# The third layer's four experts, moved tile by tile into the message loop that computes their gates

## The chip, the cores and the metric

The kernel runs on one core of a Trainium2 chip. The metric is the device time of one launch in microseconds (us). A core has five engines, each with an instruction queue of its own that is worked off in order: TensorE (PE, with its weight loads shown apart as PEld), VectorE (DVE), ScalarE (ACT), GpSimd (POOL) and SyncE (SP). They are ordered against each other by semaphores alone.

## The reference, cut to what matters

The kernel is a network of four layers on 16384 tokens of 128 channels (128 tiles of 128 tokens). The change lies in the second half of the layer with index 2: a mixture of four experts whose gates come from a graph attention over 524288 edges and one loop for each node. The experts' outputs don't depend on the attention; only their gates do.

```python
e = leaky_relu(a_src[src] + a_dst[dst], 0.2)        # 4 heads, one score an edge and head
ee = exp(e - e_max[dst])
alpha = ee / (segment_sum(ee, dst) + 1e-16)
agg = segment_sum(h[src] * alpha[:, :, None], dst) + b_gat
scores = layernorm(agg).reshape(M, HEADS, NUM_EXPERTS).mean(1)
topk_s, topk_i = top_k(scores, 2)
w = softmax(topk_s)
for ei in range(4):
    g = where(topk_i == ei, w, 0.0).sum(-1)
    hh = gelu(x @ W1[ei] + b1[ei])                  # 128 -> 256
    out = out + g[..., None] * (hh @ W2[ei] + b2[ei])   # 256 -> 128
```

## The kernel before, in words

The tokens lie in SBUF for the whole kernel (`s.x`, shown in the trace as x_resident, a row a token); `s.xt` holds their normalised form turned, channels on the partitions. Stages follow each other, each in blocks of its own; at the start of most stands `load_all` (L414), in which SP issues the stage's loads one after the other and waits for all of them.

An early stage, `edge_sort` (L1973), sorts the edges by destination and packs them into columns of 128 edges, so that a column belongs to one block of 128 destination nodes. It leaves three tables in HBM: `edge_source` (128 x 4256 words of 32 bits, an edge's source node), `edge_local` (128 x 4256 in bf16, its place in the block) and `block_map` (a column's block, and at the end the number of pairs of turns that are needed). In its sort, 13 bursts of 32 transposes (L2093) turn the keys.

`layer2_ffn` (L2407) then runs five parts in a row: `attention_terms` (normalises the tokens, stores the table of 16 values and 4 scores a node, makes `at_dst`, the destination's scores), `gather_messages` (the message loop), `attention_scores` (L2518: divides, normalises), `gates_top_two` (L353), and the expert stage: loads of the weights, then `experts` (L242). That works in 32 groups of four tiles: for each expert TensorE makes two products up, ScalarE two Gelus of 512 columns, TensorE products down (and one more that adds the bias, through `pick`, L297), and VectorE adds the result to the tokens, scaled by the gate (L321, four tiles one after the other).

The message loop, `gather_messages` (L2240), works in turns of eight columns of 128 edges, two turns (k = 0 and 1) a pair. In a turn n:

- VectorE copies the turn's source numbers (`sources`, L2319); marks each edge's place among its block's 128 nodes, eight 128x128 matrices of zeros and ones (`marked`, L2323); adds the source's to the destination's scores, in four small steps of which the last is "shifted" (`scores`, L2330 to L2337); multiplies the gathered values by the Exp (`messages`, L2342); and adds eight products to the sums of their blocks, one after the other (`summed`, L2356).
- GpSimd issues eight indirect gathers of 128 table rows each (L2301).
- TensorE turns the eight marks (`turned`, L2383), multiplies the turned marks by the destination's scores (`at_destinations`, L2393) and the marks by the messages (`out`, L2401).
- ScalarE copies the turned marks to SBUF (`hot_turned`, L2370) and takes the Exp of the shifted scores (L2365).

The order of the parts on each queue is written out in `turns_with_edges` (L2224): each part has a lag, and a round of the loop runs, for k = 0 and then 1, the parts in the listed order, each for its own earlier turn. VectorE's list is sources (lag 0), marked (1), scores (2), messages (2), summed (3); TensorE's is turned (1), out (2), at_destinations (1); ScalarE's is exp (2), hot_turned (1); GpSimd has its gathers alone. The number of pairs depends on the edges, so the loop has a fixed bound of 266 rounds (4256 / 16) and a branch in each:

```python
with engine.Fori(first // 2, most) as pair:
    with engine.If(pair < needed):
        for k in range(2):
            for lag, part in parts:
                part(2 * pair + (k - lag), (k - lag) % 2)
```

Here 137 pairs are needed for the gathers and 138 for the other engines (GpSimd's 2192 gathers are 137 x 16); the rounds that are left only branch.

Of the kernel before, what the change touches and what calls it, by code (L numbers as in the profile page):

```python
# [7 lines left out]
I32 = mybir.dt.int32  # L8
ALU = mybir.AluOpType
# [5 lines left out]
P = 128  # L15
# [1952 lines left out]
BATCH = 8  # L1968
# [4 lines left out]
def edge_sort(nc, s, t):  # L1973
# [15 lines left out]
    s.edge_source = nc.dram_tensor("edge_source", (P, SORTED), I32).ap()  # L1989
# [3 lines left out]
    with ExitStack() as stack:  # L1993
# [109 lines left out]
        with ExitStack() as inner:  # L2103
# [18 lines left out]
            local = mi.sbuf("edge_local_sb", [P, SORTED], BF16)  # L2122
            again, placed, stored, kept, mapped, spread, out_ready, ids, counted = (
                mi.sem(f"edge_{n}") for n in ("again", "placed", "stored", "kept", "mapped", "spread", "out_ready", "ids", "counted"))
            fetched = s.own_semaphores(1)[0]
            with nc.Block() as block:
# [23 lines left out]
                def _(sp):  # L2150
# [13 lines left out]
                    sp.dma_start(s.edge_source, source_id[:]).then_inc(kept, 16)  # L2164
# [4 lines left out]
                def _(v):  # L2169
# [48 lines left out]
                    c(v.tensor_scalar(node[:, 0:MAIN], extras, NODE_BITS, 2 * NODES - 1, ALU.arith_shift_right, ALU.bitwise_and))  # L2218
                    v.wait_ge(spread, 64)
# [20 lines left out]
def gather_messages(nc, s, tag, block_of, table, at_dst, sums, heads, width):  # L2240
# [6 lines left out]
    HALF = BATCH // 2  # L2247
    with ExitStack() as stack:
        m = Memory(nc, stack)
        from_node = m.sbuf(f"{tag}_from_node", [P, SORTED], I32)  # L2250
# [11 lines left out]
        ps_dst = [m.psum(f"{tag}_ps_dst{k}") for k in range(2)]  # L2262
# [3 lines left out]
        def gathering(engine):  # L2266

            return engine.value_load(block_of[0:1, SORTED:SORTED + 1], min_val=2, max_val=PAIRS - 1), PAIRS - 1
# [5 lines left out]
        def two_blocks(engine, n, j):  # L2274

            word = engine.value_load(block_of[0:1, bass.ds(BATCH * n + j, 1)], min_val=0, max_val=NODE_BLOCKS ** 2 - 1)
# [13 lines left out]
        load_all(nc, [(from_node[:], s.edge_source), (local[:], s.edge_local), (block_of[:], s.block_map)], loaded)  # L2290
        with nc.Block() as block:
# [15 lines left out]
            def _(v):  # L2307
# [3 lines left out]
                even, odd = block_of[0:1, 0:SORTED:2], block_of[0:1, 1:SORTED:2]  # L2311
                v.scalar_tensor_tensor(even, odd, float(NODE_BLOCKS), even, ALU.mult, ALU.add).then_inc(packed, 1)
                v.wait_ge(packed, 1)
# [12 lines left out]
                def scores(n, k):  # L2326
                    at = ps_dst[k][:, 0:2 * BATCH * heads].rearrange("p (j a h) -> p j a h", a=2, h=heads)
# [1050 lines left out]
```

## Time and profile before

| | |
|---|---|
| median of 3 runs | 18815.44 us (18810.73 to 18820.16) |
| profiled execution, its own time | 18809.72 us |
| its span, first to last instruction | 18808.0 us |
| TensorE busy | 13712.1 us (73%) |
| TensorE's weight loads | 10517.2 us (56%) |
| VectorE busy | 11138.4 us (59%) |
| ScalarE busy | 6442.7 us (34%) |
| GpSimd busy | 8666.8 us (46%) |
| mean granted clock of TensorE | 0.790 |
| message loop, first to last gather issue | 6888.4 to 9660.1 us |
| expert stage, its first load to the next stage's | 9849.07 to 10622.82 us |

The profile is of one execution, taken by the hardware. Its engines' shares are means over all stages; the message loop and the expert stage are a seventh and a twenty-fifth of the span, so what happens in them is read from views cut to their stretches. The chain of waits that ended last names for the whole span PE 13%, POOL 12% and DVE 6% of it, mostly lines of the last layer. A granted clock of 1.00 is 2.4 GHz, 0.50 is 1.2 GHz. A matrix product in f32 is recorded as two passes (so 8 products show as x16), a transpose as one. "issue" as the releaser of an idle stretch means that the profile shows nothing that the engine waited for; a name with q behind it (SPq, PEq) is an engine's sequencer, which issues transfers and takes branches.

### The profile page before, as it was taken

The page shows a single profiled execution, that of the slowest core. Times are in us where ns is not written, and L with a number is a line of the kernel's source. Part 1 is how long each engine was busy: PE and PEld are TensorE (multiplying, and loading weights), DVE is VectorE, ACT ScalarE, POOL GpSimd, SP SyncE. Part 2 cuts the span into 40 slices and gives each one's busy share as a digit, 9 for nine tenths or more (in the row PEclk, how much of TensorE's full clock was granted, in tenths as well). Part 3 has the DMA queues.
Part 4 walks back from the last instruction along what each step waited for, and adds up shares of the span by engine and source line. Part 5 has one row for each costly group of instructions (what it writes and reads, how often), then busy time and mean ns, then how long its engine had stood idle before and what let it go on. Part 6 is the DMA issues. An engine that isn't in the chain of part 4 may idle for free. (4 is left out here: it accounts for less than half of the span.)

```text
span 18808.0 us, 250824 instructions
## 1 busy us (share of the span) xinstructions
PE 13712.1 (73%) x67438; PEld 10517.2 (56%) x67439; DVE 11138.4 (59%) x25053; ACT 6442.7 (34%) x10413; POOL 8666.8 (46%) x9155
## 2 busy tenths in 40 slices
PE   0176258034478878888859888888888888889987
PEld 0164123012145558888856566666666666666765
DVE  8932223352477753333331367877888877888876
ACT  0010112032233221111102325555555555555554
POOL 0000220502200027777740047777777777777776
PEclk9555579556799965555559899999999999999998
DMA  0041211111100011111100065555555555555554
GB/s 27 1 67 24 62 50 50 36 50 38 43 10 12 11 16 8 8 8 8 8 7 0 32 144 80 81 80 81 81 81 81 80 82 81 81 81 81 81 80 82
DMA packets 1383960, 946.94 MB, mean 50 GB/s; under 512 B 746581, under 2 KB 1260933, under 8 KB 1381763
## 3 DMA queue, kind: packets, MB, share of 16 engines
q0 software_dynamic: 291360, 475.56, 17.3%
q1 hardware_dynamic: 1091364, 454.62, 13.3%
q8 instruction: 361, 5.91, 0.2%
q10 hardware_dynamic: 576, 8.39, 0.1%
q14 instruction: 299, 2.45, 0.1%
HBM read 770.51 MB, written 167.85 MB: 50 GB/s over the span
## 5 line engine op out<-in xcount | busy, mean ns | idle before, releaser
L2792 PE MATMUL l3c_ps_set<-l3c_table,x_turned 128*128 (+1 forms) x24576 | 6244.7, 412 | 270.0 <-DVE x_turned L2915 133.2
L2792 PEld LDWEIGHTS l3c_ps_set<-l3c_table,x_turned 128*128 128x128 f32 x24576 | 4692.6, 193 | 1698.0 <-issue 262.2
L2825 POOL DMA_INDIRECT l3c_taps<-l3c_quads,l3c_entry_at x3456 | 3274.8, 948 | 1053.0 <-issue 1012.5
L2825 POOL DMA_INDIRECT x_turned<-l3c_quads,l3c_entry_at x2688 | 2542.8, 946 | 832.3 <-issue 791.2
L2301 POOL DMA_INDIRECT l2m_taken<-l2f_table,l2m_source x2192 | 2069.4, 944 | 707.5 <-issue 703.2
L2915 DVE TENSOR_TENSOR x_turned<-l3c_ps_set,x_turned 128x288 f32<-128x288 f32 x3072 | 1381.4, 454 | 744.5 <-PE l3c_ps_set L2792 643.6
L2759 ACT ACTIVATE x_turned<-x_turned 128x1536 f32<-128x1536 f32 x1024 | 1521.3, 1486 | 32.5
L2756 ACT ACTIVATE x_turned<-x_turned,l3c_slab_row 128x384 f32<-128x384 f32 x2048 | 1087.9, 605 | 613.7 <-DMA x_turned<-l3c_heights 549.6
L2756 ACT ACTIVATE x_turned<-l3c_spread,l3c_slab_row 128x384 f32<-128x384 f32 x2048 | 1090.7, 604 | 565.8 <-PE l3c_ps_set L2792 558.0
L2356 DVE TENSOR_TENSOR l2f_sums<-l2f_sums,l2m_ps_out 128x20 f32 x2184 | 381.5, 175 | 1038.7 <-DVE l2f_sums L2356 840.6
L2393 PE MATMUL l2m_ps_dst<-l2f_at_dst,l2m_hot_t 128*128 x4400 | 979.7, 361 | 2.1 <-ACT l2m_hot_t L2370 2.0
L2393 PEld LDWEIGHTS l2m_ps_dst<-l2f_at_dst,l2m_hot_t 128*128 128x128 f32 x4400 | 971.7, 333 | 2.7 <-issue 2.6
L2401 PEld LDWEIGHTS l2m_ps_out<-l2m_message,l2m_hot 128*128 128x128 f32 x4384 | 969.1, 333 | 0.0
L2401 PE MATMUL l2m_ps_out<-l2m_message,l2m_hot 128*128 128x20 f32 x4384 | 942.9, 372 | 0.0
L2383 PE MATMUL l2m_ps_turn<-ident,l2m_hot 128*128 128x128 f32 x2200 | 540.9, 427 | 459.3 <-DVE l2m_hot L2323 459.3
L2944 DVE TENSOR_REDUCE x_turned<-l3c_taps 128x32 f32<-128x1152 f32 x384 | 817.4, 2129 | 0.0
L2365 ACT ACTIVATE l2m_message<-l2m_shifted 128x32 f32<-128x32 f32 x274 | 63.0, 230 | 2131.4 <-DVE l2m_shifted L2337 2131.4
L2079 DVE TENSOR_TENSOR x_turned<-x_turned 128x2048 f32<-128x2048 f32 (+1 forms) x442 | 745.0, 1736 | 6.7 <-ACT x_turned L2101 1.1
L2921 DVE TENSOR_REDUCE x_turned<-x_turned 128x32 f32<-128x2592 f32 x256 | 730.7, 2854 | 8.8
L2937 DVE TENSOR_TENSOR l3c_taps<-l3c_taps,l3c_ps_corner 128x1152 f32<-128x1152 f32 x384 | 517.3, 1347 | 365.4 <-DMA l3c_taps<-l3c_quads,l3c_entry_at 363.8
L2383 PEld LDWEIGHTS l2m_ps_turn<-ident,l2m_hot 128*128 128x128 f32 x2200 | 431.6, 224 | 484.5 <-issue 261.6
L2944 DVE TENSOR_REDUCE x_turned<-x_turned 128x32 f32<-128x1152 f32 (+1 forms) x384 | 655.1, 1706 | 0.0
(647 smaller groups left out, 19449.9 us busy)
## 6 DMA issues: line engine op xcount, KB each, us to landing
x_turned<-l3c_heights SPq DMA_DIRECT2D x512, 192.0 KB
l3c_spread<-l3c_heights SPq DMA_DIRECT2D x512, 192.0 KB
l3c_taps<-l3c_quads,l3c_entry_at POOLq DMA_INDIRECT x3456
l3c_quads<-l3p_corners SPq DMA_DIRECT2D x256, 192.0 KB, 3.5
x_turned<-l3c_quads,l3c_entry_at POOLq DMA_INDIRECT x2688
l2m_taken<-l2f_table,l2m_source POOLq DMA_INDIRECT x2192, 2.6
s_mix<-in_L_conv_weights SPq DMA_DIRECT2D x64, 512.0 KB, 10.0
l_slots<-l0z_empty SPq DMA_DIRECT2D x1, 18432.0 KB, 66.5
```

The lines of the kernel that those rows point to most:

```text
L2079: last = v.tensor_tensor(view(target)[:, half, :, :], low, high, pick)
L2301: q.indirect_dma_start(taken[:, k, j, :], None, table, bass.IndirectOffsetOnAxis(ap=source[:, k, j:j + 1], axis=0)).then_inc(gathered[k], 16)
L2383: last = p.transpose(ps_turn[j // HALF][:, (j % HALF) * P:(j % HALF + 1) * P], hot[:, k, j, :], s.ident[:])
L2393: last = p.matmul(ps_dst[k][:, 2 * heads * j:2 * heads * (j + 1)], hot_t[:, k, j, :], at_dst[:, bass.ds(b, 1), :].rearrange("p b r -> p (b ...
L2401: last = p.matmul(ps_out[k][:, j * ROW:(j + 1) * ROW], hot[:, k, j, :], message[:, k, j, :], start=True, stop=True)
L2756: last = a.activation(hats[:, m % 2, j, :], spread[m % 2], ACT.Abs, bias=slab_row[:, j:j + 1])
L2759: act_hat.did(a.activation(hats[:, m % 2, :, :], hats[:, m % 2, :, :], ACT.Relu, bias=1.0, scale=-1.0), f"hat{m}")
L2792: last = p.matmul(ps_set[number % BANKS][:, 0:WIDE], hats[:, m % 2, j, i * P:(i + 1) * P], values, start=(j == 0), stop=(j == SLABS - 1))
L2825: q.indirect_dma_start(taps[g][:, j - gathered[g].start, :], None, quads, bass.IndirectOffsetOnAxis(ap=entry_at[:, k, j:j + 1], axis=0)).t ...
L2915: mix.did(v.tensor_tensor(prods[:, number % K, :, :], values, across, ALU.mult), f"wide{number}")
L2921: mix.did(v.tensor_reduce(sampled[:, k % 2, g * CV:(g + 1) * CV], prods.rearrange("p n c x -> p c n x"), AX_XY, ALU.add), f"dense{g}")
L2944: mix.did(v.tensor_reduce(sampled[:, k % 2, (DENSE + g) * CV:(DENSE + g + 1) * CV], pixels.rearrange("p q c -> p c q"), AX, ALU.add), f"su ...
```

## The change

The experts' computation leaves its stage. Inside the message loop, at the end of a pair of turns, each engine gets an extra step for one tile of tokens: TensorE the eight products down of this tile and the eight products up of the next one, ScalarE the eight Gelus (128 columns each) of the next one, VectorE the addition of the bias to the four experts' outputs (128x512), which at the same time brings them from PSUM to SBUF, and SP the store of these 128x512 values to HBM. The extra step stands behind a second branch, `pair < 3 + 127`, beside the first one. Tile 0's products up and Gelus stand ahead of the loop, tile 127's products down and its addition behind it. The weights are loaded with the loop's tables. A new stage, `combine`, stands where the experts stood: SP loads the stored outputs by tile into a ring of eight, and VectorE adds them to the tokens, scaled by the gates, in fours.

Beside that, the source numbers become 16 bits wide (`edge_source` is stored from a copy made in the sort), the block map is loaded as two halves, even and odd columns, word by word, that VectorE packs into one table of half the length (the odd half lands in buffers that the loop uses later), and the destination products of the two turns share one bank (`ps_dst`; `at_destinations` now waits for turn n - 1's "shifted", where it waited for turn n - 2's).

```diff
-def turns_with_edges(engine, pairs, parts):
+def turns_with_edges(engine, pairs, parts, ahead=None, first=None):
     lags = max(lag for lag, _ in parts)
-    first = 2 + lags + lags % 2 if lags else 2
+    first = first or (2 + lags + lags % 2 if lags else 2)
...
                 for lag, part in parts:
                     part(2 * pair + (k - lag), (k - lag) % 2)
+        if ahead:
+            with engine.If(pair < first // 2 + TILES - 1):
+                ahead(engine.bass.s_assert_within(pair - first // 2, 0, TILES - 2, ...))

+class ExpertsAhead:
...
+        self.hidden = m.sbuf(f"{tag}_hidden", [P, n_exp, self.chunks, P])
+        self.done = m.sbuf(f"{tag}_done", [P, n_exp * C])
+        self.ps = [m.psum(f"{tag}_ps{half}") for half in range(2)]
...
+        def up(tile, half):
+            if half == 0:
+                self.vec.need(p, "biased", tile - 1)
+            hold(p, self.s)
+            for i, e, n in self.of_half(half):
+                last = p.matmul(self.ps[half][:, i * P:(i + 1) * P], self.w1[:, e, n * P:(n + 1) * P], self.s.xt[:, bass.ds(P * tile, P)], start=True, stop=True)
+            self.pe.did(last, f"up{half}")
+        def down(tile):
+            self.act.need(p, "gelu0", tile)
+            for e in range(self.n_exp):
+                for n in range(self.chunks):
+                    last = p.matmul(self.ps[0][:, e * C:(e + 1) * C], self.hidden[:, e, n, :], self.w2[:, e, n, :], start=(n == 0), stop=(n == self.chunks - 1))
+            self.pe.did(last, "down")
...
+        def gelu(tile):
+            for half in (1, 0):
+                self.pe.need(a, f"up{half}", tile)
+                for i, e, n in self.of_half(half):
+                    last = a.activation(self.hidden[:, e, n, :], self.ps[half][:, i * P:(i + 1) * P], ACT.Gelu, bias=self.b1[:, e, n:n + 1])
+                self.act.did(last, f"gelu{half}")
...
+        def add_bias(tile):
+            self.pe.need(v, "down", tile)
+            v.wait_ge(self.stored, 16 * tile + 1)
+            self.vec.did(v.tensor_tensor(self.done[:], self.ps[0][:], self.b2[:].rearrange("p e c -> p (e c)"), ALU.add), "biased")
...
+    def on_sync(self, sp):
+        with sp.Fori(0, TILES) as tile:
+            self.vec.need(sp, "biased", tile)
+            hold(sp, self.s)
+            sp.dma_start(self.store[...], self.done[:]).then_inc(self.stored, 16)

 def gather_messages(...):
-        from_node = m.sbuf(f"{tag}_from_node", [P, SORTED], I32)
+        from_node = m.sbuf(f"{tag}_from_node", [P, SORTED], I16)
...
-        ps_dst = [m.psum(f"{tag}_ps_dst{k}") for k in range(2)]
+        ps_dst = m.psum(f"{tag}_ps_dst")
...
-        load_all(nc, [(from_node[:], s.edge_source), (local[:], s.edge_local), (block_of[:], s.block_map)], loaded)
+        load_all(nc, [(from_node[:], s.edge_source), (local[:], s.edge_local), (block_of[:, 0:WORDS], pairs[:, :, 0]),
+                      (odd_a[:, 0:CUT], pairs[:, 0:CUT, 1]), (odd_b[:, 0:WORDS - CUT], pairs[:, CUT:WORDS, 1]),
+                      (block_of[:, WORDS:WORDS + 1], s.block_map[:, SORTED:SORTED + 1])] + ahead.loads, loaded)
...
-                turns_with_edges(v, computing(v), [(0, sources), (1, marked), (2, scores), (2, messages), (3, summed)])
+                add_bias = ahead.on_vector(v)
+                turns_with_edges(v, computing(v), [(0, sources), (1, marked), (2, scores), (2, messages), (3, summed)], add_bias, FIRST_TURNS)
+                add_bias(TILES - 1)
...
-                turns_with_edges(a, computing(a), [(2, exp), (1, hot_turned)])
+                gelu = ahead.on_scalar(a)
+                gelu(0)
+                turns_with_edges(a, computing(a), [(2, exp), (1, hot_turned)], lambda tile: gelu(tile + 1), FIRST_TURNS)
...
-                    weigh.need(p, "shifted", n - 2)
+                    weigh.need(p, "shifted", n - 1)
...
-                turns_with_edges(p, computing(p), [(1, turned), (2, out), (1, at_destinations)])
+                def down_and_next_up(tile):
+                    down(tile)
+                    up(tile + 1, 1)
+                    up(tile + 1, 0)
+                up(0, 1)
+                up(0, 0)
+                turns_with_edges(p, computing(p), [(1, turned), (2, out), (1, at_destinations)], down_and_next_up, FIRST_TURNS)
+                down(TILES - 1)

 def layer2_ffn(nc, s, t):
...
-        experts(nc, s, "l2e", gates, ...)
+        combine(nc, s, "l2c", gates, store)

+def combine(nc, s, tag, gates, store):
+    RING, SOME = 8, 4
...
+                def body(lap):
+                    for r in range(RING):
+                        if not isinstance(lap, int):
+                            vec.need(sp, f"sum{r // SOME}_{n_exp - 1}", lap - 1)
...
+                        sp.dma_start(ring[:, r, :, :].rearrange("p e c -> p (e c)"), source).then_inc(fetched[r], 16)
...
+                with v.Fori(0, LAPS) as lap:
+                    vec.did(v.tensor_copy(gate_tile[:], gates[:, bass.ds(RING * lap, RING), :]), "gate_tile")
+                    vec.need(v, "gate_tile", lap)
+                    for b in range(RING // SOME):
+                        some = range(SOME * b, SOME * (b + 1))
+                        for r in some:
+                            v.wait_ge(fetched[r], 16 * lap + 16)
+                        for e in range(n_exp):
+                            for r in some:
+                                last = v.scalar_tensor_tensor(rows, ring[:, r, e, :], gate_tile[:, r, e:e + 1], rows, ALU.mult, ALU.add)
+                            vec.did(last, f"sum{b}_{e}")
+                            vec.need(v, f"sum{b}_{e}", lap)
```

## Rows read from the trace of the kernel before

**Rows 1.** Windows: us, busy PE, PEld, DVE, ACT, POOL, granted clock, DMA share, GB/s.
```profile
6950.00:8000.00 1050.00, 891.76 (x4152) 882.22 (x4152) 387.53 (x1559) 136.78 (x312) 783.89 (x831) 0.50 0.15 8
9670.00:9795.00 125.00, 2.62 (x13) 2.53 (x12) 0.27 (x2) 0.00 (x0) 0.00 (x0) 0.50 0.00 0
```

**Rows 2.** The gathers' line, L2301: shortest, median, longest in ns; waits; landing.
```profile
L2301 POOL DMA_INDIRECT l2m_taken<-l2f_table,l2m_source x2192: 939/945/1047, 6888.4 to 9660.1; - x200
...
  issue: 703.2, 2191
...
DMA to landing us min/median/max: 2.2/2.6/3.4
```

**Rows 3.** Timeline of one pair: start, us, engine, line, operation, [idle before, releaser].
```profile
8012.05 0.17 DVE L2319 COPY l2m_source<-l2m_from_node 128x8 int32 x1 [2.15 <-DMA l2m_taken<-l2f_table,l2m_source]
...
8013.63 1.57 PEld L2383 LDWEIGHTS l2m_ps_turn<-ident,l2m_hot 128*128 128x128 f32 x8 [1.68 <-issue]
...
8014.08 0.19 DVE L2337 TENSOR_TENSOR l2m_shifted<-l2m_least,l2m_ps_dst 128x32 f32<-128x32 f32 x1
...
8014.38 0.23 ACT L2365 ACTIVATE l2m_message<-l2m_shifted 128x32 f32<-128x32 f32 x1 [7.84 <-DVE l2m_shifted L2337]
...
8015.64 1.08 ACT L2370 ACTIVATE l2m_hot_t<-l2m_ps_turn 128x512 f32<-128x512 f32 x2 [1.04 <-PE l2m_ps_turn L2383]
...
8020.03 0.17 DVE L2356 TENSOR_TENSOR l2f_sums<-l2f_sums,l2m_ps_out 128x20 f32 x1 [0.19 <-DVE l2f_sums L2356]
...
8021.97 0.17 DVE L2319 COPY l2m_source<-l2m_from_node 128x8 int32 x1 [1.76 <-DMA l2m_taken<-l2f_table,l2m_source]
8022.10 1.23 DVE L2323 TENSOR_TENSOR l2m_hot<-l2m_ps_lanes,l2m_local 128x1024 f32<-128x1024 f32 x1
...
8023.38 1.57 PEld L2383 LDWEIGHTS l2m_ps_turn<-ident,l2m_hot 128*128 128x128 f32 x8 [1.24 <-DVE l2m_hot L2323]
...
8028.35 3.53 PEld L2393 LDWEIGHTS l2m_ps_dst<-l2f_at_dst,l2m_hot_t 128*128 128x128 f32 x16
```

**Rows 4.** Timeline: VectorE's first instruction behind the message loop.
```profile
9800.46 0.43 DVE L2541 TENSOR_SCALAR l2n_inv<-l2f_sums 128x512 f32<-128x512 f32 x1 [130.00 <-PEq L416]
```

**Rows 5.** Timeline: start and end of the expert stage.
```profile
9849.07 0.93 SPq L421 DMA_DIRECT2D l2f_w<-in_L_ffn_W  x2
9850.05 3.47 SPq L421 DMA_DIRECT2D l2f_b<-in_L_ffn_b  x2
...
10620.61 1.13 DVE L321 SCALAR_TENSOR_TENSOR x_resident<-l2e_ps_y,l2e_gate_tile,x_resident 128x128 f32 x4 [3.09 <-PE l2e_ps_y L297]
...
10622.82 0.35 SPq L421 DMA_DIRECT2D l3c_v_w<-in_L_conv_v_w  x1
```

**Rows 6.** Timeline: an addition of 128x512 on VectorE that reads PSUM.
```profile
6850.52 0.69 DVE L2505 TENSOR_TENSOR l2f_at_dst<-l2a_node,l2a_ps 128x512 f32<-128x512 f32 x1 [0.75 <-PE l2a_ps L2486]
```

**Rows 7.** Timeline: ScalarE changes its table in another stage.
```profile
3917.32 1.28 ACT L1607 ACT_TABLE_LOAD   x1
3918.62 0.63 ACT L1607 ACTIVATE l1c_size<-l1c_size 64x512 f32<-64x512 f32 x1
```

**Rows 8.** Timeline of TensorE's weight loads: a burst of transposes in the edge sort.
```profile
553.82 5.97 PEld L2093 LDWEIGHTS edge_ps_turned<-ident,x_turned 128*128 128x128 f32 x32 [27.31 <-DVE x_turned L2079]
```

**Rows 9.** Windows of the same burst and behind it, columns as in rows 1.
```profile
553.00:558.90 5.90, 5.08 (x24) 5.08 (x25) 5.90 (x13) 2.05 (x2) 0.00 (x0) 0.50 0.00 0
559.00:562.30 3.30, 1.03 (x9) 0.79 (x8) 3.11 (x11) 1.94 (x2) 0.00 (x0) 1.00 0.00 0
```

**Rows 10.** Window of the kernel's first load, columns as in rows 1.
```profile
3.00:32.00 29.00, 0.00 (x0) 0.00 (x0) 0.00 (x0) 0.00 (x0) 0.00 (x0) 1.00 1.04 287
```

**Rows 11.** Timeline: the loads before the message loop, first issue and first work behind.
```profile
6872.33 0.33 SPq L421 DMA_DIRECT2D l2m_from_node<-edge_source  x1
...
6883.91 0.23 POOL L2294 IOTA l2m_hot_t<- 128x128 int32 x1 [934.73 <-SPq L2291]
```

**Rows 12.** Timeline: an operation on 4096 words in the edge sort.
```profile
966.76 4.71 DVE L2214 TENSOR_SCALAR edge_node<-x_turned 128x4096 int32<-128x4096 int32 x1
```

More of the change, by code:

```diff
@@ L2237, in turns_with_edges, with __init__, of_half, on_tensor @@
                     part(2 * pair + (k - lag), (k - lag) % 2)
-def gather_messages(nc, s, tag, block_of, table, at_dst, sums, heads, width):
+        if ahead:
+            assert most >= first // 2 + TILES - 1
+            with engine.If(pair < first // 2 + TILES - 1):
+                ahead(engine.bass.s_assert_within(pair - first // 2, 0, TILES - 2, skip_runtime_bounds_check_because="the branch bounds it"))
+class ExpertsAhead:
+    def __init__(self, nc, stack, s, tag, t, store):
+        m = Memory(nc, stack)
+        self.s, self.store = s, store
+        n_exp, _, hidden = t["L2_ffn_W1"].shape
+        self.n_exp, self.chunks = n_exp, hidden // P
+        self.w1 = m.sbuf(f"{tag}_w1", [C, n_exp, hidden])
+        self.w2 = m.sbuf(f"{tag}_w2", [P, n_exp, self.chunks, C])
+        self.b1 = m.sbuf(f"{tag}_b1", [P, n_exp, self.chunks])
+        self.b2 = m.sbuf(f"{tag}_b2", [P, n_exp, C])
+        self.hidden = m.sbuf(f"{tag}_hidden", [P, n_exp, self.chunks, P])
+        self.done = m.sbuf(f"{tag}_done", [P, n_exp * C])
+        self.ps = [m.psum(f"{tag}_ps{half}") for half in range(2)]
+        self.pe = Steps(m.sem(f"{tag}_pe"), ["up1", "up0", "down"])
+        self.act = Steps(m.sem(f"{tag}_act"), ["gelu1", "gelu0"])
+        self.vec = Steps(m.sem(f"{tag}_vec"), ["biased"])
+        self.stored = m.sem(f"{tag}_stored")
+        self.loads = [(self.w1[:], t["L2_ffn_W1"].rearrange("e c f -> c e f")),
+                      (self.w2[:], t["L2_ffn_W2"].rearrange("e (n f) c -> f e n c", f=P)),
+                      (self.b1[:], t["L2_ffn_b1"].rearrange("e (n f) -> f e n", f=P)),
+                      (self.b2[:].rearrange("p e c -> p (e c)"), t["L2_ffn_b2"].rearrange("e c -> (e c)").partition_broadcast(P))]
+    def of_half(self, half):
+        each = self.n_exp // 2
+        return [(i, half * each + i // self.chunks, i % self.chunks) for i in range(each * self.chunks)]
+    def on_tensor(self, p):
+        def up(tile, half):
[11 more added lines that the diff above has]
+            self.pe.did(last, "down")
+        return down, up
+    def on_scalar(self, a):
+        def gelu(tile):
[4 more added lines that the diff above has]
+                self.act.did(last, f"gelu{half}")
+        return gelu
+    def on_vector(self, v):
+        def add_bias(tile):
+            self.pe.need(v, "down", tile)
+            v.wait_ge(self.stored, 16 * tile + 1)
+            self.vec.did(v.tensor_tensor(self.done[:], self.ps[0][:], self.b2[:].rearrange("p e c -> p (e c)"), ALU.add), "biased")
+        return add_bias
+    def on_sync(self, sp):
+        sp.sem_inc(self.stored, 1)
+        with sp.Fori(0, TILES) as tile:
+            self.vec.need(sp, "biased", tile)
+            hold(sp, self.s)
+            sp.dma_start(self.store[bass.ds(tile, 1), :, :].rearrange("a p c -> (a p) c"), self.done[:]).then_inc(self.stored, 16)
+        sp.wait_ge(self.stored, 16 * TILES + 1)
@@ L2244, in gather_messages @@
+def gather_messages(nc, s, tag, block_of, table, at_dst, sums, heads, width, ahead):
     SORTED = s.edge_source.shape[1]
```

70 lines of the change are left out of this document (47 added, 23 removed).

## The prediction, made before any run of the changed kernel

> **What bounds the kernel now.** I read the granted clock by stretch first, then the message loop's gathers, then one pair of turns in order of time, then the start and end of the expert stage. In the stretch of the message loop [rows 1] the reader is to see TensorE busy 892 of 1050 us (85%) at a granted clock of 0.50, and GpSimd busy 75%. The busy share doesn't name the bound: GpSimd issues 2192 gathers, the first at 6888.4 and the last at 9660.1 us, each 0.945 us, with idle time put down to its own issue between them [rows 2]. That is 2771.7 / 2191 = 1.265 us a gather, 16 x 1.265 = 20.24 us a pair of turns, without a break. In the pair in order of time [rows 3] VectorE's turn runs from the copy of the sources at 8012.05 to the last sum at 8020.03 + 0.17, 8.15 us; then it waits 1.76 us for a landing gather. TensorE's turn (8 transposes, 8 products with the message, 8 with the destination) runs from 8023.38 to 8028.35 + 3.53 = 8031.88, 8.50 us for 40 recorded passes, 0.2125 us each, and then waits for VectorE's next marks. So the gathers set the pace, and both other engines have some 1.5 us to spare in a turn, some 3 in a pair. After the last edges come rounds of the loop that only branch: no engine works in the rest of the 125 us [rows 1], and VectorE idles for 130.00 us [rows 4].
>
> **What goes.** The expert stage, from its first load at 9849.07 to the next stage's first load at 10622.82 [rows 5]: -773.7 us.
>
> **What comes, part by part.**
> *The loop.* Behind each of the 127 pairs 3 to 129 (tiles 0 to 126) TensorE gets eight products down and eight up, ScalarE eight Gelus, VectorE one addition of 128x512, SP one store. A product in f32 is two recorded passes, so TensorE gets 16 + 16. Both engines' own work would fit. What decides is the order: VectorE's addition stands in its queue behind the pair's sums and waits for "down", which stands in TensorE's queue behind the pair's last turn. Behind the waiting addition stand the next pair's source copy, marks, scores and sums, and TensorE, GpSimd and ScalarE wait for those. So the second TensorE turn, the products down, and VectorE's next turn form one chain, where before they ran beside the gathers. It goes round so, from the end of "down":
> - to the start of the addition 0.44, as from the end of the transposes' weight loads at 8013.63 + 1.57 to ScalarE's copy at 8015.64 [rows 3];
> - the addition 0.69, as the 128x512 addition from PSUM [rows 6], with 0.1 for the branch: 0.8;
> - VectorE's first turn 8.15 [rows 3], and in it a table load. Exp and Gelu now alternate, and each change loads a table: 1.28 us, with the activation 0.02 behind it [rows 7]. The second load of the pair, for Gelu, falls where ScalarE idles; that for Exp stands between "shifted" (8014.08) and the Exp at 8014.38, which VectorE awaits: 1.30;
> - 0.1, then copy and marks of the second turn, 8021.97 to 8022.10 + 1.23: 1.36; 0.05 to the transposes;
> - TensorE's second turn 8.50, and "down" 16 x 0.2125 = 3.4.
>
> Sum 24.1. For the table, the Trainium skill (ScalarE: Activation LUTs, What ACT_TABLE_LOAD costs) has 1283 ns for the load and a drain of some 1380 ns for every change of set, which speaks against this change. The load agrees with the row; no such drain stands around it there. By the page the chain would be 1.38 longer, +175 us over 127 pairs.
>
> ScalarE can be late on top of this. It must finish the Gelus before that load. "Shifted" is there 0.44 + 0.8 + (8014.08 + 0.19 - 8012.05 = 2.22) = 3.46 after "down". A Gelu of 128 columns lies between the Exp of 32 (0.23 [rows 3]) and the activation of 512 (0.63 [rows 7]); I take 0.3, near the lower. If the products up run at half clock they end at 3.4, the Gelus at 3.4 + 0.44 + 1.2 = 5.0, 1.6 late. The clock may rise within the burst: "down", "up" and the next transposes are 40 passes of 128 columns with hardly a hole. The nearest rows are the edge sort's bursts of 32 transposes, 13 of them alike: in the one that begins at 553.82 the clock is 0.50 until 558.9 and 1.00 from 559 on [rows 8, 9]. A rise 5.15 us behind the start of the burst is 1.75 behind the end of "down"; the rest of "up" then takes 0.8 and not 1.65, and ScalarE is 0.75 late. With an earlier rise it is not late. I take 0.4, half of that: **24.5 us** a pair. The second turn and "down" I leave at half clock: they lie before the rise, and the loop alone never left 0.50. The loop: 127 x (24.5 - 20.24) = +541 us. Bounds of a pair: 20.24 (gathers) and 25.7 (24.1 + 1.6). Break-even, with all other terms below, is at 24.26.
>
> *The rounds that only branch.* 128 remain, 124 us, 0.97 each on TensorE's sequencer [rows 1, 4]. Each gets a second condition, so three branches where two were. Nothing to half a round more is the nearest reading, a full round the upper end; I take half, +62 us (0 to 124). Nothing hides it.
> *The new stage.* 512 additions scaled by a gate, four in 1.13 [rows 5], 0.05 between fours: 151 us on VectorE. Its 33.5 MB come at 287 GB/s, the rate of the kernel's first load [rows 10], in 117. The ring has eight tiles and refills by fours: 1.05 MB in 3.65, plus 2.6 to landing as for a gather [rows 2], is 6.25, against 4.9 of work on the other four. A lap of eight is 4.9 + 6.25 = 11.1; 16 laps and 6 for the first fill: +184 (157 on VectorE alone; 240 at half the rate).
> *The loads before the loop.* Now 6872.33 to 6883.91, 11.6 us [rows 11]. The block map now comes as 4256 single words. The two issues of the biases, one of them of 1024 such words, took 3.47 [rows 5]; 4256 words at that price are 14.4 us of issue at the most, and I take 12. With 0.93 + 3.47 for the issues of the weights that move here, 1 for the others and 3 until the last has landed that is 20, in which the transfers themselves lie: +9 (0 to 30).
> *The rest.* In the sort one copy of 4256 words, 4.9 by the 4.71 of 4096 [rows 12], less half the store, 1.1 MB, 3.8 us: +1. One more "down", addition and store behind the loop: 3.4 + 0.44 + 0.69 + 2.6 = +7. The stores, 0.26 MB in 24 us, go at nothing: the queues are nearly idle there, and the addition has a full pair until it needs its buffer back. If that cover were gone, the addition would wait and the chain with it. One bank of destination products instead of two costs nothing: they are overwritten only after the pair's messages, which TensorE awaits first anyway. The first "up" and Gelu lie under the first two turns' gathers.
>
> Sum: -773.7 + 541 + 62 + 184 + 9 + 1 + 7 = +30. The profiled execution of 18809.7 us becomes 18840; it lies 5.7 under the median of the runs, so 18845. About 0.2% (38 us) is what a measurement of this kernel can tell from no change, and the forecast lies within it.
>
> **Rivals.**
> *The clock stays up in the loop, and the gathers stay the bound.* Then the second turn and "down" take half, the chain is 24.1 - 5.95 = 18.2, and a pair stays at 20.24: -511, 18304 us. For it: experts bring dense products where there were none, and the burst of the sort did lift the clock. Against it: behind that burst it was 1.00 only for a few us, and the loop with TensorE 85% busy stays at 0.50; the second turn begins some 12 us behind "down". Chance 0.14.
> *ScalarE becomes the link that ends last: slower.* Its place is between the Gelus and the next Exp. If the clock doesn't rise in time, or Gelu costs more than 0.3, the pair is 25.7: +152 on the forecast, 18997 us. It decides as soon as the Gelus end over 3.46 us behind "down". For it: that the rise came late in the sort's burst. Against it: eight transposes more stand behind the burst here, and an early phase suffices. The drain of the page has the same place: 19020. Chance 0.16.
>
> **Chances.** The forecast's case has 0.70. Its own range is a pair of 23.8 to 25.0 with the branches from 35 to 90 us: 18730 to 18940, so of it some 0.18 lie below -38 us, 0.39 within, 0.43 above. Faster: 0.70 x 0.18 + 0.14 = 0.27; same: 0.27; slower: 0.70 x 0.43 + 0.16 = 0.46. The range runs from 18690, the case's lower end with the new stage on VectorE alone, to 19020, the second rival; it leaves out the first rival and a little more.
>
> **What would show it.** Right: pairs of some 24.5 us; GpSimd waiting some 4 us a pair for messages; VectorE's addition waiting some 5 us for TensorE; table loads twice in each of the 127 pairs; a clock of 1.00 for part of each pair only; about 190 us of branching behind the edges; a new stage of 184 us in which VectorE waits for loads. Wrong: gathers without a break (first rival), a clock of 0.50 throughout or the Exp waiting for Gelus (second), a pair under 23 us or over 26, a stage of over 240 us, or loads before the loop of over 40.

## The result, and the profile after

The changed kernel takes 18787.12 us (median of 20 runs, 18782.21 to 18797.08) against 18815.36 us of the kernel before in the same measurement (18810.60 to 18821.35): a ratio of 0.9985, 95% interval 0.9978 to 0.9992. It is 28 us faster. The prediction was 18845 us, 30 slower. The span of the profiled execution is 18785.6 us, 22.4 less than that of before.

The loop first, in the two views that answer to [rows 1, 2]: the windows of the same stretch (us, then busy PE, PEld, DVE, ACT, POOL, granted clock, DMA share, GB/s), and the line of the gathers with what GpSimd waited for.

```profile
6950.00:8000.00 1050.00, 909.34 (x4801) 879.47 (x4801) 351.09 (x1336) 312.25 (x680) 653.77 (x693) 0.64 0.16 17
```

```profile
L2388 POOL DMA_INDIRECT l2m_taken<-l2f_table,l2m_source x2192: 938/944/965, 6912.7 to 10217.3; - x200
...
  issue: 662.5, 2054
  DVE l2m_message L2429: 572.2, 129
```

GpSimd's gathers no longer follow each other without a break: before 129 of them it waits for VectorE's messages, 572.2 us in all or 4.4 us a pair. TensorE is 87% busy at a mean clock of 0.64. The loop has a new bound, and the timeline of one pair shows which (start, us, engine, line, operation, [idle before, releaser]); it answers to [rows 3].

```profile
9014.73 3.24 PEld L2288 LDWEIGHTS l2x_ps<-l2x_w,l2x_hidden 128*128 128x128 f32 x16
...
9018.31 0.69 DVE L2307 TENSOR_TENSOR l2x_done<-l2x_ps,l2x_b 128x512 f32<-128x512 f32 x1 [5.32 <-PE l2x_ps L2288]
...
9019.09 2.36 ACT L2298 ACTIVATE l2x_hidden<-l2x_ps,l2x_b 128x128 f32<-128x128 f32 x8 [8.35 <-PE l2x_ps L2281]
...
9019.18 0.17 DVE L2406 CAST l2m_source<-l2m_from_node 128x8 int32 x1 [0.17 <-issue]
...
9021.21 0.19 DVE L2424 TENSOR_TENSOR l2m_shifted<-l2m_least,l2m_ps_dst 128x32 f32<-128x32 f32 x1
9021.49 1.28 ACT L2454 ACT_TABLE_LOAD   x1
9022.78 0.23 ACT L2454 ACTIVATE l2m_message<-l2m_shifted 128x32 f32<-128x32 f32 x1
...
9028.65 0.18 DVE L2443 TENSOR_TENSOR l2f_sums<-l2f_sums,l2m_ps_out 128x20 f32 x1 [0.19 <-DVE l2f_sums L2443]
...
9030.36 1.57 PEld L2474 LDWEIGHTS l2m_ps_turn<-ident,l2m_hot 128*128 128x128 f32 x8 [0.81 <-DVE l2m_hot L2410]
...
9035.33 3.53 PEld L2484 LDWEIGHTS l2m_ps_dst<-l2f_at_dst,l2m_hot_t 128*128 128x128 f32 x16
...
9038.74 3.53 PEld L2288 LDWEIGHTS l2x_ps<-l2x_w,l2x_hidden 128*128 128x128 f32 x16
...
9042.72 0.69 DVE L2307 TENSOR_TENSOR l2x_done<-l2x_ps,l2x_b 128x512 f32<-128x512 f32 x1 [5.71 <-PE l2x_ps L2288]
```

The products down run from 9014.73 to 9017.97; VectorE's addition stands in its queue and has waited 5.32 us for them; only behind it comes the next pair's source copy, at 9019.18. "Shifted" is ready at 9021.40, the last Gelu ends at 9021.45, the load of the Exp table starts at 9021.49 and the Exp at 9022.78. VectorE's first turn ends with the last sum at 9028.83, TensorE's second turn runs from 9030.36 to 9038.86, 8.50 us, and the next products down end at 9042.27, 24.30 us behind the ones above. This is the chain of the prediction, link by link.

The loads before the loop answer to [rows 11] (SP's issues, and the first work behind them):

```profile
6879.10 0.33 SPq L422 DMA_DIRECT2D l2m_from_node<-edge_source  x1
...
6879.95 0.58 SPq L422 DMA_DIRECT2D l2f_block_of<-edge_block_map  x1
6880.58 6.25 SPq L422 DMA_DIRECT2D l2m_hot<-edge_block_map  x1
6886.87 5.22 SPq L422 DMA_DIRECT2D l2m_taken<-edge_block_map  x1
6892.14 0.44 SPq L422 DMA_DIRECT2D l2f_block_of<-edge_block_map  x1
6892.63 1.93 SPq L422 DMA_DIRECT2D l2x_w<-in_L_ffn_W  x2
6894.60 9.99 SPq L422 DMA_DIRECT2D l2x_b<-in_L_ffn_b  x2
...
6908.16 0.23 POOL L2381 IOTA l2m_hot_t<- 128x128 int32 x1 [953.87 <-POOLq L417]
```

Then the rounds that only branch, which answer to [rows 4]. In the timeline of before, TensorE's last product and the next block's first load:

```profile
9669.06 3.56 PE L2393 MATMUL l2m_ps_dst<-l2f_at_dst,l2m_hot_t 128*128 x16
...
9796.30 0.35 SPq L421 DMA_DIRECT2D l2n_rows<-in_L_ffn_b_gat  x1
```

and in that of after, where tile 127's products down and its addition still follow (and its store, not shown):

```profile
10226.35 3.56 PE L2484 MATMUL l2m_ps_dst<-l2f_at_dst,l2m_hot_t 128*128 x16
...
10358.73 3.78 PE L2288 MATMUL l2x_ps<-l2x_w,l2x_hidden 128*128 128x128 f32 x16 [128.82 <-issue]
10362.54 0.69 DVE L2307 TENSOR_TENSOR l2x_done<-l2x_ps,l2x_b 128x512 f32<-128x512 f32 x1 [134.43 <-PE l2x_ps L2288]
...
10370.00 0.43 DVE L2684 TENSOR_SCALAR l2n_inv<-l2f_sums 128x512 f32<-128x512 f32 x1 [6.76 <-PEq L417]
```

From the end of the last product to the end of the rounds it was 123.7 us (9672.6 to 9796.3), and is 128.8 (10229.9 to 10358.7).

The new stage takes the place of that in [rows 5]; of its timeline the first issue, one lap of eight tiles, and the next stage's first load:

```profile
10418.65 29.34 SPq L2561 DMA_DIRECT2D x_turned<-l2f_store  x24
...
10434.99 0.18 DVE L2570 COPY l2c_gate_tile<-l2f_gates 128x32 f32 x1 [0.47 <-DVE x_resident L2579]
10436.15 4.66 DVE L2579 SCALAR_TENSOR_TENSOR x_resident<-x_turned,l2c_gate_tile,x_resident 128x128 f32 x16 [0.97 <-DMA x_turned<-l2f_store]
10440.97 4.66 DVE L2579 SCALAR_TENSOR_TENSOR x_resident<-x_turned,l2c_gate_tile,x_resident 128x128 f32 x16 [0.15 <-DVE x_resident L2579]
10446.07 0.18 DVE L2570 COPY l2c_gate_tile<-l2f_gates 128x32 f32 x1 [0.44 <-DVE x_resident L2579]
...
10598.16 0.34 SPq L422 DMA_DIRECT2D l3c_v_w<-in_L_conv_v_w  x1
```

The stretches add up to the difference of the spans:

| stretch | forecast, us | measured, us | from |
|---|---|---|---|
| expert stage to new stage | -773.7 + 184 = -589.7 | -594.2 | 773.75 [rows 5] to 10598.16 - 10418.65 = 179.5 |
| first gather to last product of the loop | +541 | +533.0 | 9672.6 - 6888.4 = 2784.2 to 10229.9 - 6912.7 = 3317.2 |
| rounds that only branch | +62 | +5.1 | 123.7 to 128.8 |
| behind them, to VectorE's next work | +7 | +7.1 | 9800.46 - 9796.30 to 10370.00 - 10358.72 |
| loads before the loop | +9 | +17.5 | 11.6 [rows 11] to 6908.16 - 6879.10 = 29.1 |
| stages ahead of the loads, with the sort | +1 | +6.8 | 6872.33 to 6879.10 |
| last layer | 0 | +2.3 | 18808.0 - 10622.8 to 18785.6 - 10598.2 |
| sum | +30 | -22.4 | |

The +6.8 is not the sort: its new copy takes 2.38 us, and the next stage's first load is issued at 987.22 us, where it was 987.00. Nor does it belong to the change: in a second profile of the same changed kernel the loads start at 6872.44 us. In the profiled executions below they start at 6872 to 6888; a part of this size is scatter.

### The profile page after: what moved, and what is told of

It reads as the page before. It is cut to its first block and busy times, and to the rows that moved or that the text cites. A ratio compares the mean times of both kernels' runs of the same rounds, so it can differ in the third digit from the quotient of the medians.

```text
span 18785.6 us, 256110 instructions
## 1 busy us (share of the span) xinstructions
PE 13500.6 (72%) x67950; PEld 10480.0 (56%) x67951; DVE 11234.7 (60%) x25167; ACT 6883.3 (37%) x11444; POOL 8671.0 (46%) x9153
## 5 line engine op out<-in xcount | busy, mean ns | idle before, releaser
L2492 PE MATMUL l2m_ps_out<-l2m_message,l2m_hot 128*128 128x20 f32 x4384 | 802.4, 336 | 234.8 <-DVE l2m_message L2429 234.8
L2492 PEld LDWEIGHTS l2m_ps_out<-l2m_message,l2m_hot 128*128 128x128 f32 x4384 | 800.1, 281 | 269.2 <-issue 269.1
L2298 ACT ACTIVATE l2x_hidden<-l2x_ps,l2x_b 128x128 f32<-128x128 f32 x1024 | 289.4, 371 | 1137.7 <-PE l2x_ps L2281 1121.5
L2094 PE MATMUL edge_ps_turned<-ident,x_turned 128*128 128x128 f32 x416 | 78.2, 375 | 790.3 <-DVE x_turned L2080 790.3
L1014 POOL DMA_INDIRECT l0r_row<-l_results,l0r_at x256 | 258.2, 1008 | 835.6 <-DVE l0r_at L1032 762.3
```

The lines of the kernel that those rows point to most:

```text
L2492: last = p.matmul(ps_out[k][:, j * ROW:(j + 1) * ROW], hot[:, k, j, :], message[:, k, j, :], start=True, stop=True)
```

## The experiments

**What a branch costs.** TensorE's sequencer is the slowest engine in the rounds that only branch. Its records there, which the views above don't list, are read from the trace. The theories: the forecast's half round for the third branch; a branch that is nearly free; and L, a branch that costs about 0.27 us while a pause inside each round went away with the place of the code.

```diff
+        if s:
+            with engine.If(pair < first // 2 + TILES - 1):
+                hold(engine, s)
```

The edit also puts six turns ahead of the loop, as the changed kernel does, so the loop's code lies elsewhere too.

> The kernel before, with a second branch alone in each round of VectorE, ScalarE and TensorE (in its body one semaphore increment), no experts moved. Three theories of what a second branch costs in the 128 rounds that only branch, in which TensorE's sequencer is the slowest at 0.97 us before and 1.00 after the change. The forecast's: half a round, so 1.45 us a round and about 18877 us. Theory B, the branch is nearly free: 0.97 + 0.03 = 1.00 us a round with the pause of 0.285 us between the round's register instruction and its first branch still there, about 18820 us. Theory L, the branch costs 0.27 us, and the pause is one of code placement that comes and goes with where the loop lies: 1.24 us with the pause or 1.01 us without it, 18850 or 18820 us, but in both the second branch and the gap behind it make 0.27. Pairs of turns stay at 20.24 us in all three.

Measured: 18838.57 us in one run, pairs of 20.245 us, and a round of 0.999 us.

```diff
                 p.wait_ge(packed, 1)
+                for _ in range(3):
+                    hold(p, s)
```

> The kernel before, with three semaphore increments on TensorE ahead of the message loop, so that its code lies three instructions further on; nothing else. Theory L (the pause of 0.285 us in each round belongs to where the loop's code lies): the pause goes to about 0.06, a round falls from 0.97 to about 0.74 us, the 128 rounds from 124 to about 95, the time to about 18787 us. Theory B (the pause belongs to the loop itself): 0.97 us a round and 18815 us. If the pause comes and goes with the code's place but three instructions don't move it far enough, it stays, and the test says nothing against L.

Measured: 18791.34 us in one run (the kernel before beside it: 18818.70), and a round of 0.74 us. One round of TensorE's sequencer in the four kernels, medians over some 100 rounds, us:

```
                    register  pause  branch  gap    2nd branch  gap    add    gap    loop branch  gap    round
before              0.035     0.285  0.214   0.063  -           -      0.036  0.061  0.218        0.058  0.970
code moved by 3     0.035     0.058  0.214   0.058  -           -      0.036  0.061  0.218        0.059  0.738
branch alone        0.035     0.058  0.214   0.058  0.212       0.058  0.036  0.061  0.208        0.058  0.999
after               0.035     0.058  0.214   0.058  0.212       0.058  0.036  0.061  0.208        0.058  0.999
```

The same two instructions, a register operation and the branch behind it, stand 0.285 us apart in the kernel before and 0.058 in the other three. Three increments ahead of the loop, which a round doesn't execute, are enough to take the pause away. A second branch costs 0.212 + 0.058 = 0.27 us a round (35 us over 128 rounds), and the pause that went is worth 0.227 (29 us): +0.03 net in the round, +5.1 us in the stretch. The theory of the nearly free branch falls, as does half a round. The stage ends accordingly: in the moved kernel's timeline the next block's first load comes 95.4 us after the last product (9677.96 to 9773.32) and not 123.7, and VectorE idles 101.69 us where it was 130.00 [rows 4], 28 us less both times.

```profile
9676.74 1.22 PE L2395 MATMUL l2m_ps_dst<-l2f_at_dst,l2m_hot_t 128*128 x5
...
9773.32 0.35 SPq L421 DMA_DIRECT2D l2n_rows<-in_L_ffn_b_gat  x1
...
9777.49 0.43 DVE L2543 TENSOR_SCALAR l2n_inv<-l2f_sums 128x512 f32<-128x512 f32 x1 [101.69 <-PEq L416]
```

With the pause gone TensorE's round (0.738) is hardly longer than VectorE's (0.719). The rest of the 20 us by which the kernel with the branch alone lies above the one before is not in this stretch, which takes 129.2 us in it against 123.7: its loads start 15 us later, at 6887.3.

That raised the question what the change gains at all. The moved kernel, which has none of the change, was timed beside the changed one on one chip.

> The kernel before with TensorE's code three instructions further on, once more and timed. In the single run its round that only branches took 0.74 us for 0.97, and it ran 27 us faster than the kernel before. If that is the code's place: 28 to 30 us less, a ratio near 0.9985, as fast as the changed kernel within 5 us. If it was scatter: a ratio of 1.000.

> The changed kernel itself, beside the one above on the same chip: 0.9985 of the kernel before. If the gain of the change is what the pause of TensorE's sequencer gave back, the two are equal within 5 us; if the change gains by itself, it is faster than the moved one by over 10 us.

Measured, against 18809.87 us of the kernel before: moved 18782.31 us, ratio 0.9984 (0.9975 to 0.9993); changed 18777.11 us, ratio 0.9983 (0.9974 to 0.9992). The two lie 5 us apart, far within either interval. The moved kernel's round is 0.738 us again. So the whole measured gain of the change is as large as what the pause gives back, which a kernel without the change gets as well. By the stretches, what the experts' move saves elsewhere is about as much as the 35 us that its third branch costs in the rounds that only branch.

**Whether the table load lies on the chain.**

```diff
-                    ... ACT.Gelu, bias=self.b1[:, e, n:n + 1])
+                    ... ACT.Exp, bias=self.b1[:, e, n:n + 1])
```

> The changed kernel with Exp where the experts have Gelu, so that ScalarE never changes its table in the loop (the experts' hidden values are other ones by this). If the load for Exp lies on the chain, as forecast: a pair falls from 24.46 by 1.28 to 1.30 to about 23.17 us, the loop by 164 us, the time to about 18623 us. If ScalarE's load is hidden and something else sets the pair: 24.46 us and 18787 us.

Measured: 18660.40 us, 127 less than the changed kernel; a pair 23.41 us on average, 1.05 less where 1.28 was expected. The load is on the chain, but not all of it comes back. From the end of "shifted" to the start of the Exp it is 1.58 us on average with the load and 0.44 without; the shortest of these waits are 1.39 and 0.11. So ScalarE is 0.19 us late on average in the changed kernel (0.4 was forecast) and 0.33 here: without the load the Gelus are the link more often. The Exp in their place takes as long as they do, 0.37 us for 128 columns.

**Whether the chain or TensorE's own work sets the pair.** The same steps, in other places of the queues:

```diff
+                    if late and late[:2] == (k, part):
+                        with engine.If(pair < first // 2 + TILES - 1):
+                            late[2](...)
...
-    ... (3, summed)], add_bias, FIRST_TURNS)
+    ... (3, summed)], None, FIRST_TURNS, (1, messages, add_bias))
-    ... [(2, exp), (1, hot_turned)], lambda tile: gelu(tile + 1), FIRST_TURNS)
+    ... [(2, exp), (1, hot_turned)], None, FIRST_TURNS, (0, hot_turned, gelu))
-    ... (1, at_destinations)], down_and_next_up, FIRST_TURNS)
+    ... (1, at_destinations)], next_up, FIRST_TURNS, (0, at_destinations, down))
```

> The changed kernel with the experts' steps spread over the pair: TensorE's products down behind its first turn and the products up behind its second, the Gelus behind ScalarE's first copy of turned marks, VectorE's addition behind the second turn's messages; the same work. If the chain through the waiting addition sets the pair of 24.46 us, as forecast, it goes, and a pair comes down to TensorE's own work, 2 x 8.50 + 3.4 + 1.9 to 3.4 = 22.3 to 23.8 us: 84 to 274 us less, 18513 to 18703 us. If TensorE is already full, so that the order of the steps changes nothing: 24.3 to 24.6 us and within 0.2% of 18787 us. If the clock never rises in the loop once the products no longer follow each other: the upper end, 23.8 us, and a granted clock of 0.50.

Measured: 18541.74 us (18528.19 to 18544.60), ratio 0.9851 (0.9835 to 0.9867); a pair of 22.39 us. The order of the steps cost 2.07 us a pair. The edit moves four steps at once, so it shows this of their order and not of one of them; that the addition was the link is read from its own row. It waits 386.1 us for TensorE in the 128 tiles,

```profile
L2310 DVE TENSOR_TENSOR l2x_done<-l2x_ps,l2x_b x128: 690/692/693, 6988.5 to 10105.7; 128x512 f32<-128x512 f32 x128
...
  PE l2x_ps L2291: 386.1, 128
```

where in the changed kernel it was

```profile
L2307 DVE TENSOR_TENSOR l2x_done<-l2x_ps,l2x_b x128: 690/692/693, 6988.2 to 10362.5; 128x512 f32<-128x512 f32 x128
...
  PE l2x_ps L2288: 843.0, 128
```

(134.4 us of the 843.0 and 134.5 of the 386.1 are the single wait at the loop's end, so a pair's wait falls from 5.6 to 2.0 us.) The pair lies between the bounds given, nearer the lower, and the clock did rise:

```profile
7200.00:9800.00 2600.00, 2243.09 (x13017) 2160.41 (x13017) 959.49 (x3602) 855.07 (x1858) 1753.51 (x1859) 0.72 0.17 19
```

In this stretch TensorE waits for no other engine any more; its one row of waits is its own issue between the products with the destinations:

```profile
PE l2m_ps_dst L2487 <- issue: 338.5, 709, 0.6
```

So TensorE's own queue sets the pair now, 2.15 us above the 20.24 of the gathers.

**The rounds skipped.** Laps of 24 rounds, each behind a branch, in the changed kernel and in the one before:

```diff
-    with engine.Fori(first // 2, most) as pair:
-        with engine.If(pair < needed):
+    with engine.Fori(0, -(-(most - start) // SOME)) as lap:
+        with engine.If(SOME * lap + start < needed):
+            with engine.Fori(0, SOME) as one:
+                pair = engine.bass.s_assert_within(SOME * lap + one + start, start, most - 1, ...)
+                with engine.If(pair < needed):
```

> The changed kernel with its message loop in laps of 24 rounds, each lap behind a branch of its own, so that laps behind the last edges are skipped whole: 9 rounds and 5 laps that only branch where there were 128 rounds. If the 129 us behind the last edges are nothing but rounds of TensorE's sequencer at 1.00 us: 9 x 1.0 + 5 x 0.75 = 13 us are left, 116 less, about 18671 us. If something else holds the stage there (a store, a drain), the stretch stays near 129 us. Pairs stay at 24.4 to 24.5 us.

> The kernel before with the same laps. 9 rounds at 0.74 to 0.97 us and 5 laps at 0.75 are 10 to 13 us where there were 124: about 112 less, 18703 us. Then the difference between the two kernels with laps, 18703 and 18671, tells what the change is worth without the rounds that only branch: about 30 us less, by the terms read from the trace (-594 for the stage, +533 for the loop, +17 for the loads, +7 behind the loop, +7 elsewhere), nearly what it is with them.

Measured: 18684.78 us for the changed kernel, 18708.70 for the one before. From the last product to tile 127's products down it is now 12.5 us where it was 128.8:

```profile
10231.40 3.56 PE L2489 MATMUL l2m_ps_dst<-l2f_at_dst,l2m_hot_t 128*128 x16
10247.48 0.79 PE L2293 MATMUL l2x_ps<-l2x_w,l2x_hidden 128*128 128x128 f32 x2 [12.52 <-issue]
```

The stretch is rounds and nothing else. The whole changed kernel gained 102 us and not 116; its pairs are 24.53 us here, 0.07 longer, which is some 9 of the missing 14; on the chip of these runs the kernel before is 6 us slower as well (18821.58 us). Without most of the idle rounds, and so with neither the pause nor the third branch's 35 us, the change is worth 24 us by these two single runs.

**The single words.**

```diff
-                      (block_of[:, 0:WORDS], pairs[:, :, 0]), (odd_a[:, 0:CUT], pairs[:, 0:CUT, 1]), (odd_b[:, 0:WORDS - CUT], pairs[:, CUT:WORDS, 1]),
+                      ... [(at[:, 0:e - f], s.block_map[:, f:e]) for at, f, e in parts]
...
+                    v.scalar_tensor_tensor(block_of[0:1, f // 2:e // 2], at[:, 1:e - f:2], float(NODE_BLOCKS), at[:, 0:e - f:2], ALU.mult, ALU.add)
```

> The changed kernel with the block map loaded in three whole runs of words instead of 4256 single words, and packed from them by VectorE. The stage of the loads took 29.1 us after the change against 11.6 before, with 12.0 us in the issues of the map and 10.0 in those of the biases (3.5 before). If each issue has its own price, the map's 12 fall to about 1 and the biases stay at 10: the stage takes 18 us. If the biases wait behind the map's single words in the queue, they fall back to 3.5 as well: 12 us. If the map's words are no more than hidden work: 29 us.

Measured: 18777.28 us, and the stage of the loads takes 13.0 us (6874.98 to 6888.00).

```profile
6875.82 0.28 SPq L422 DMA_DIRECT2D l2m_hot<-edge_block_map  x1
6876.15 0.24 SPq L422 DMA_DIRECT2D l2m_hot_t<-edge_block_map  x1
6876.44 0.36 SPq L422 DMA_DIRECT2D l2m_taken<-edge_block_map  x1
...
6878.25 6.40 SPq L422 DMA_DIRECT2D l2x_b<-in_L_ffn_b  x2
...
6888.00 0.23 POOL L2380 IOTA l2x_done<- 128x128 int32 x1 [938.35 <-POOLq L417]
```

Both theories had a part. The map's issues fall from 12.0 to 0.9 us, and the biases' from 9.99 to 6.40. With the words ahead of them the same two issues took 7.23 to 10.35 us in the other runs, so 0.8 to 4 us of them were owed to the words. They don't come down to the 3.47 of [rows 5]; one of them is spread over 128 partitions now, where it was a row for each expert, but that this is the reason was not shown.

**All together**, the spread steps, the laps and the map in whole runs:

> The spread experts, the laps and the map in whole runs together. If the three are independent: 18542 - 116 - 11 to 17 = 18409 to 18415 us. If the chip's clock goes another way in the spread loop once its branches change: up to 180 us more (a pair of 23.8 for 22.4).

Measured: 18403.93 us (18401.28 to 18411.74), ratio 0.9779 (0.9766 to 0.9792), 8 us under the middle of what was expected, with pairs of 22.41 us. The three add up within 8 us, as independent ones would. This version beats both kernels.

## Why the prediction was wrong, by its steps

**The bound before** was read as it is: every experiment with the old loop has pairs of 20.24 to 20.27 us.

**The loop** came out as worked out: 24.46 us a pair against 24.5, +533 us against +541. That the order of the experts' steps makes a chain is shown by the spread version, and the load of the Exp table by the version with one table. ScalarE's lateness was sized at 0.4 us and measured 0.19 on average; the other links come to 24.27 us where 24.1 was forecast, so two small misses cancel. One sentence ahead of the chain was wrong by the prediction's own rows, though the sum doesn't use it: "Both engines' own work would fit". TensorE's is 2 x 8.50 + 32 x 0.2125 = 23.8 us at half clock, more than the 20.24 of the gathers. The spread version shows it: without the chain the pair falls by 2.07 us only, and TensorE's own queue holds it at 22.39. The order is thus about half of what the loop lost, and not all that decides. The page of the Trainium skill that the prediction cited (ScalarE: Activation LUTs, What ACT_TABLE_LOAD costs) has a drain of some 1380 ns with each change of set. The trace doesn't show it on this chain: where the Gelus are in time, 1.39 us lie between "shifted" and the Exp, and 1.28 of them are the load. Here the measurement decides.

**The rounds that only branch** are the step that failed: "Nothing to half a round more is the nearest reading, a full round the upper end; I take half, +62 us". Measured +5.1. A third branch of TensorE's sequencer costs 0.27 us, not 0.48, and in the same rounds a pause of 0.23 us went that the 0.97 us of before contained. The first is a mis-sized term (+35 and not +62). The second the prediction did not have: it took all of the 0.97 us as the price of two branches, and 0.23 of it hung on where the code lay. The two make up 57 us, of 58 by which the forecast missed the medians (the other terms' misses nearly cancel), and they turn its sign. The step's bounds, 0 to 124 us, held the value; the one chosen between them did not.

**The loads** were short by 8.5 us. The issues of the single words took the 12 us that were forecast, but not by a price for each word, so that is luck: the issue of 2128 words took 0.58 us, that of 2048 behind it 6.25, and that of the last 80 still 5.22. The biases behind them took 9.99 us, with 3.47 forecast from the stage where only the weights stood ahead of them and where one of them had another shape. **The new stage** came out at 179.5 us for 184, with laps of 11.08 us for 11.1, but partly by another way: VectorE waits 16.2 us for loads in the whole stage, 6.0 of them for the first fill, where the forecast had some 27 and 6, and spends the rest of the lap on copies of the gates and waits for its own additions. **The rest** behind the loop was right (+7.1 for +7).

**The rivals.** The clock was up in part of each pair only, 0.64 in the mean, so the gathers did not stay the bound. ScalarE as the last link, with pairs of 25.7 us, comes near in one pair of six (25.24 us), as the last section shows.

## What to carry to other kernels

When an engine's queue is in order, an instruction that waits for the end of another engine's turn makes a chain of the two, however small it is: here the places of the experts' steps alone, with a waiting addition of 0.7 us as the link, cost 2.07 us a pair. Where a loop has rounds that do nothing, look at the sequencer's records and not only at the engines: a round costs what its slowest sequencer takes for its branches, a lap of rounds behind a branch of its own saves nearly all of it, and a change of a fraction of a per cent there can come from where the code lies. Before a small gain is credited to an edit, time the old kernel with its code moved by a few instructions.

## What the runs showed of the hardware that was not expected

**A pause by the place of the code.** Two neighbouring instructions of TensorE's sequencer stand 0.285 or 0.058 us apart, round after round, by where the loop lies. Of all the kernels of this case only the one before has the 0.285; with its loop in laps that kernel has 0.058 too. The Trainium skill (Runtime: NRT & Kernel Launch, Instruction fetch mechanics) says that instructions are fetched in blocks and that crossing the border of a block is mostly hidden. That such a border lies between the two in the kernel before would fit, but no run here shows it; shown is that three instructions ahead of the loop decide.

**The branch by engine.** In the rounds that only branch the sequencers take, with two branches, 0.970 (TensorE), 0.719 (VectorE), 0.586 (GpSimd) and 0.442 us (ScalarE) a round, and with three 0.999, 0.905 and 0.593 us (TensorE, VectorE, ScalarE). The Trainium skill (Advanced Engine Details and Errata, Control Flow Timing) has some 108 ns for a compare and branch; here a further one, with the gap behind it, costs 0.15 us on ScalarE, 0.19 on VectorE and 0.27 on TensorE, and the measurement decides.

**Pairs in a cycle of six.** The pairs of the changed loop are not alike. Their lengths, from VectorE's source copies of turn 0, in us, from 8408.09 on:

```
24.01 24.39 25.24 24.73 24.30 24.09 24.01 24.39 25.24 24.74 24.30 24.10 24.01 24.40 25.24 24.72
```

What differs is when TensorE's clock rises. By the trace's records of the granted clock it goes from 0.50 to 1.00 at 6.18, 4.83, 3.99, 3.48, 3.09 and 2.87 us behind the start of the products down, and so on again; the pairs that follow take 25.24, 24.73, 24.30, 24.09, 24.01 and 24.39 us. A late rise makes a long pair, but the rise isn't all of it, as the earliest goes with 24.39. Ahead of the pair of 24.39 us the products down start at 8427.65, ahead of the pair of 25.24 us at 8451.64. Windows of 2 us, the one 2.35 us behind the first start, the other 4.36 us behind the second (columns as above):

```profile
8430.00:8432.00 2.00, 1.97 (x15) 1.78 (x14) 0.69 (x1) 0.00 (x0) 1.39 (x3) 0.87 0.11 7
...
8456.00:8458.00 2.00, 2.00 (x12) 2.00 (x12) 1.77 (x4) 0.78 (x4) 1.39 (x3) 0.54 0.41 131
```

The clock of the first is mostly up, 0.87, that of the second still 0.54. So in the timeline of the second the products up take 3.19 us for their 16 passes, and the Exp's table load waits for the Gelus:

```profile
8455.06 3.19 PEld L2281 LDWEIGHTS l2x_ps<-x_turned,l2x_w 128*128 128x128 f32 x16
8455.62 0.69 DVE L2307 TENSOR_TENSOR l2x_done<-l2x_ps,l2x_b 128x512 f32<-128x512 f32 x1 [5.71 <-PE l2x_ps L2288]
8457.22 2.40 ACT L2298 ACTIVATE l2x_hidden<-l2x_ps,l2x_b 128x128 f32<-128x128 f32 x8 [9.56 <-PE l2x_ps L2281]
...
8458.52 0.19 DVE L2424 TENSOR_TENSOR l2m_shifted<-l2m_least,l2m_ps_dst 128x32 f32<-128x32 f32 x1
8459.64 1.28 ACT L2454 ACT_TABLE_LOAD   x1
```

"Shifted" ends at 8458.71 and the load starts at 8459.64, 0.93 us behind; ahead of the pair of 24.39 us it is 0.10, the least that the trace shows. The Trainium skill (TensorE: Matmul & The Clock Gate, Part 1) says that the watch over the engine's activity runs free of the kernel, so that the moment of a rise depends on where the watch stands. A cycle that returns after six rounds of the same work would fit that. In the kernel with one table, whose pairs are 23.41 us in the mean, the cycle has seven. No run here was made to show it.
